# LSTM over windows of three and four nodes: the high halves of the packed inputs are copied by VectorE

## The diff under test

ScalarE's copy takes only the low half (part 1) of the windows. VectorE copies the high half (part 0) after the cell state of the same unit and before its hidden state, once all gates of that unit are done, and counts it in a semaphore of its own, for which TensorE waits as well. To place the copies, the VectorE loops of stages 3 and 4 are unrolled and the last round of stage 2 is taken out of its loop.

```diff
+def units_of_pack(z, it, i):
+
+    p, nb, stream = PERIOD[z], LSTM_BATCHES[z], i % 2
+    return units_before(2 if p == 3 else 4, FIRST_BATCH[z] + it * 2 * nb + stream * nb + nb)
...
-                source = Hv[:, first:first + nb, :, step:step + p * (N // p - 1) + 1:p]
-                target = packed(z, i).rearrange("p (k b w) -> p b k w", k=2, w=N // p)
-                A_.copy(target, source).then_inc(packed_ready, 1)
+                A_.copy(packed(z, i, 1), windows(z, it, stream, step, 1)).then_inc(packed_ready, 1)
...
                                 pe.wait_ge(packed_ready, it * (2 * p) + (packs0[z] + 2 * s + a + 1))
+                                pe.wait_ge(packed_hi_ready, it * (2 * p) + (packs0[z] + 2 * s + a + 1))
...
+                def pack_hi(z_, it, i):
+                    step, stream = divmod(i, 2)
+                    D.tensor_copy(packed(z_, i, 0), windows(z_, it, stream, step, 0)).then_inc(packed_hi_ready, 1)
+
+                def packs_behind_unit(it, a, s_):
+                    u, g, _ = unit_offsets(a, s_)
+                    later = behind.get((z, it, 2 * s_ + a), [])
+                    for z_, it_, i in later:
+                        dve.wait_ge(gate_ready, it * L['gates'] + L['gates0'] + GATES_AHEAD + g + len(gates_of(s_)))
+                        dve.wait_ge(h_ready, units_of_pack(z_, it_, i) + H_AHEAD)
+                        pack_hi(z_, it_, i)
...
                             cell_state(it, a, s_)
+                            packs_behind_unit(it, a, s_)
...
-                elif z < 5:
-                    with dve.Fori(0, L['iters']) as it:
+                elif z == 2:
+                    with dve.Fori(0, L['iters'] - 1) as it:
                         for s_ in range(p):
                             for a in range(2):
                                 cell_state(it, a, s_)
+                                hidden_state(it, a, s_)
+                    for s_ in range(p):
+                        for a in range(2):
+                            cell_state(L['iters'] - 1, a, s_)
+                            packs_behind_unit(L['iters'] - 1, a, s_)
+                            hidden_state(L['iters'] - 1, a, s_)
+                elif z < 5:
+                    for it in range(L['iters']):
+                        for s_ in range(p):
+                            for a in range(2):
+                                cell_state(it, a, s_)
+                                packs_behind_unit(it, a, s_)
                                 hidden_state(it, a, s_)
```

More of the change, by code:

```diff
@@ L267, in build_program @@
         ln_var_ready, ln_std_ready, ln_scales, ln1_done = sem("ln_var_ready"), sem("ln_std_ready"), sem("ln_scales"), sem("ln1_done")
-        low_psum = sem("low_psum")
+        low_psum, packed_hi_ready = sem("low_psum"), sem("packed_hi_ready")
         radius_ready, radius_row = sem("radius_ready"), sem("radius_row")
@@ L1397, in _ @@
                 second_layer_sums(g)
+            behind = packs_behind()
             for z in STAGES:
```

## The program it belongs to

```python
def step(carry, x_t):
    h, c = carry
    g = x_t @ Wih.T + h @ Whh.T + bias
    i, f, gg, o = jnp.split(g, 4, axis=-1)
    c = jax.nn.sigmoid(f) * c + jax.nn.sigmoid(i) * jnp.tanh(gg)
    h = jax.nn.sigmoid(o) * jnp.tanh(c)
    return ((h, c), None)
...
for p in range(1, MAX_SKIP + 1):
    nw = Tv // p
    wins = h[:, :nw * p, :].reshape(Bv * nw, p, Hd)
    last = _lstm_last(Wih[p - 1], Whh[p - 1], bih[p - 1], bhh[p - 1], wins)
    idx = jnp.arange(nw) * p + (p - 1)
    h = h.at[:, idx, :].set(last.reshape(Bv, nw, Hd))
```

## Where the time went without the edit

| | |
|---|---|
| median of three runs | 1296.78 us (1296.38 to 1296.82) |
| the profiled execution | 1297.19 us, span 1295.5 us |
| TensorE busy, of the span | 1117.7 us (86%) |
| VectorE busy | 1053.4 us (81%) |
| ScalarE busy | 827.2 us (64%) |
| copies of L601, period 3 and its last round | 36, from 966.9 us on |
| copies of L601, period 4 | 32, from 1113.2 us on |
| chain that ended last | PE 39%, DVE 38%, ACT 13% |

### Its profile

One profiled execution on the slowest core, in us unless ns is written; L12 is line 12 of the kernel. 1 busy time (PEld: TensorE's weight loads), 2 busy tenths in 40 slices (PEclk: granted clock), 3 DMA queues, 4 the chain that ended last, 5 costly groups with the idle time before them and its releaser, 6 DMA issues.

```text
span 1295.5 us, 20918 instructions
## 1 busy us (share of the span) xinstructions
PE 1117.7 (86%) x5316; PEld 739.6 (57%) x5316; DVE 1053.4 (81%) x4143; ACT 827.2 (64%) x1924; POOL 118.3 (9%) x346
## 2 busy tenths in 40 slices
PE   6889998888756664499999999999999999899997
PEld 5677777777635553288788854433334444445444
DVE  6988888888999998668866568877777787678887
ACT  4555555555356663022377768877779998987883
POOL 4222222222200000022000000000000000000000
PEclk9999999999967666599999999999999999999999
DMA  8300000000000000000000000000000000002114
GB/s 238 98 1 1 1 1 1 2 1 1 1 1 0 1 1 0 1 0 0 0 1 0 0 0 0 0 1 0 0 0 1 0 0 0 1 1 66 49 33 114
DMA packets 23036, 19.93 MB, mean 15 GB/s; under 512 B 788, under 2 KB 17848, under 8 KB 22968
## 3 DMA queue, kind: packets, MB, share of 16 engines
q1 hardware_dynamic: 22968, 19.22, 5.3%
HBM read 10.83 MB, written 8.39 MB: 15 GB/s over the span
## 4 chain that ended last, share of the span: by engine, by line
PE 39%; DVE 38%; ACT 13%; issue 6%; DMA 1%; DVEq 1%; SPq 1%; ACTq 0%; POOL 0%; POOLq 0%
PE bank L650 39%; DVE work L930 15%; ACT work L614 6%; DVE step_cols L930 4%; ACT work L622 3%; DVE work L1144 2%; DVE work L1146 2%; ACT step_cols L485 2%; DVE work L1409 2%; DVE H L1428 1%; DVE work L1415 1%; DVE work L1413 1%; DVE H L930 1%; DMA X<-in_x_dram 1%; DVE work L1428 1%
## 5 line engine op out<-in xcount | busy, mean ns | idle before, releaser
L650 PE MATMUL bank<-work 128*128 128x1 f32 (+46 forms) x1050 | 290.7, 408 | 36.8 <-DVE work L930 24.4
L930 DVE SCALAR_TENSOR_TENSOR work<-work 128x12 f32<-128x12 f32 (+5 forms) x726 | 229.9, 346 | 79.8 <-ACT work L622 75.5
L650 PEld LDWEIGHTS bank<-work 128*128 128x128 f32 x1050 | 241.3, 318 | 87.4 <-DVE work L930 82.9
L614 ACT ACTIVATE work<-bank,bias_cols,sign_tmp 128x512 f32<-128x512 f32 (+2 forms) x364 | 248.3, 761 | 31.2 <-PE bank L650 30.8
L650 PE MATMUL bank<-work,split_weights 128*128 128x512 f16 (+2 forms) x768 | 172.7, 371 | 6.2 <-DVE work L1428 4.3
L650 PEld LDWEIGHTS bank<-work,split_weights 128*128 128x128 f16 x768 | 71.2, 98 | 96.0 <-DVE work L1428 11.5
L622 ACT ACTIVATE work<-work 128x512 f32<-128x512 f32 (+2 forms) x132 | 81.5, 622 | 53.1 <-DVE work L1409 26.6
L650 PE MATMUL bank<-H,split_weights 128*128 x336 | 81.3, 393 | 8.4 <-ACT work L614 6.3
L650 PE MATMUL bank<-H,gate_weights 128*128 x192 | 85.0, 597 | 1.3 <-ACT H L578 1.1
L650 PE MATMUL bank<-normal_turned,split_weights 128*128 128x504 f16 (+1 forms) x396 | 80.6, 355 | 6.5 <-ACT work L614 6.5
L650 PE MATMUL bank<-pack_tile,split_weights 128*128 128x512 f16 x360 | 82.5, 379 | 4.2 <-ACT work L614 4.2
(11 more groups left out here) (318 smaller groups left out, 2115.1 us busy)
## 6 DMA issues: line engine op xcount, KB each, us to landing
out_dram<-X SPq DMA_DIRECT2D x32, 256.0 KB, 2.4
w<-in_L_gnn_W_dram SPq DMA_DIRECT2D x2, 64.0 KB
wg<-in_L_gnn_Wg_dram SPq DMA_DIRECT2D x2, 64.0 KB
X<-in_x_dram SPq DMA_DIRECT2D x8, 0.5 KB, 10.8
adj_s<-in_adj_dram SPq DMA_DIRECT2D x1, 64.0 KB, 2.0
bias_rows<-in_L_gnn_b_dram SPq DMA_DIRECT2D x2, 0.5 KB
bias_rows<-in_L_gnn_bg_dram SPq DMA_DIRECT2D x2, 0.5 KB
bias_rows<-in_L_gnn_bih_dram SPq DMA_DIRECT2D x1, 8.0 KB
```

Of the source, the lines that this page charges most:

```text
L614: A_.activation(unit(gate_slot[a][gi], z), unit(bank[4 * a + gi], z), GATE_FUNC[gi], bias=bias_cols[:, c:c + 1], scale=1.0 if p == 1 else ...
L650: return T.matmul(dst, lhsT, rhs, start=kw.get("start", True), stop=kw.get("stop", True))
L930: return D.scalar_tensor_tensor(dst, in0, scalar, in1, op0, op1)
```

## Measured

Run time stayed within half a per cent, down by 0.42%.

The changed kernel took 1291.62 us (median of six runs, 1290.41 to 1292.05) against 1296.69 us before (1296.35 to 1297.20) in the same comparison: a ratio of 0.9958, 95% interval 0.9948 to 0.9968. It is 5.1 us faster; 1295.8 us had been predicted.

The account below looks back on a forecast made before the run. TensorE's matmuls and VectorE's loop with the tanh were taken to run almost level, the VectorE loop setting a round's end. 1296.8 less 1.0 us from the short stage, other terms cancelling, gave 1295.8 us, range 1292.5 to 1300.5.

Parts of the forecast that it names:

- VectorE's half fits into the tanh window: Periods 3 and 4: VectorE's copy, 0.6 us at stride 3, 0.74 us at stride 4, fits or just about fills 0.69 us.
- The feared overrun: Period 4: copy at 1.0 us overruns by 0.28 us in some 26 units, kernel about 1303 us; slower: chance 0.25.
- Nearly all of ScalarE's win becomes idle time: 66 large copies: ScalarE wins some 0.45 us each, but tanh waits for L1415, so nearly all turns into idle time.
- small savings where the copy ends just after the cell state, and small overruns, cancel: Savings where the copy now ends just after the cell state, and small overruns in period 4, should about cancel.
- A plain gain in the short stage of 168 elements: Four units of the 168-element stage: with VectorE's copy at 0.7 us, the product starts 0.25 us earlier each, 1 us.

## Review

### Why the prediction was wrong

The kernel became 5.1 us faster (ratio 0.9958, 0.9948 to 0.9968); 1.0 us had been forecast, all of it from the short stage of 168 elements. The main cause is the relief of ScalarE in the places where the tanh really stood behind the copy. Counted on top of the written-out loops, it makes 3.5 of the 5.3 us by which the traces differ at the end of the LSTM; the other 1.8 us come from VectorE's written-out loops. Two terms failed. The loops were not counted at all (1.8 us), and the small savings and overruns outside the short stage were said to cancel, where they come to 2.5 us. The short stage itself came out near its 1.0 us, but partly by luck.

Further kernels are named below. In one only the loops were written out and no copy was moved ("the loops alone", 1295.19 us, against 1297.40 us for the kernel before beside it). In two others, with the same loops, only some of the copies were divided. Places are the starts of the tanh in the trace before: stage 3 ends at 1105.87, the short stage at 1122.45.

- **VectorE's half fits into the tanh window: right, and with more room than thought.** Estimated were 0.6 and 0.74 us, from the cost of writing H with a stride; measured are 0.414 and 0.419 us. A strided read of 16-bit numbers did not cost what a strided write costs. The feared overrun, with 1303 us, did not come: 0.36 us of the window stay idle. (Its sum had two slips that changed nothing: 1.0 us in a window of 0.69 us is 0.31 us too long, not 0.28, and the large copies are 62, not 66.)

- **Nearly all of ScalarE's win becomes idle time: right for the rounds of period 3 with 504 elements, wrong elsewhere.** Between the tanhs at 1002.71 and 1105.87 the changed kernel gains 1.29 us and the kernel with the loops alone 1.23 us, so the divided copies add 0.06 us in four rounds. Within each round they do bring the tanh after the second stream's first step forward by 0.31 us (3.45 to 3.14 us), and three units later the interval grows from 4.47 to 4.75 us, because TensorE, busy without a gap (twelve matmuls every 2.55 us in both traces), is not ready: ScalarE's gates there wait 0.53 us for it, where they waited 0.22 us before. The two rows, before and then after:

```profile
1071.32 2.79 ACT L614 ACTIVATE work<-bank,bias_cols,sign_tmp 128x504 f32<-128x504 f32 x4 [0.22 <-PE bank L650]
```

  and of the kernel after:

```profile
1069.51 2.79 ACT L618 ACTIVATE work<-bank,bias_cols,sign_tmp 128x504 f32<-128x504 f32 x4 [0.53 <-PE bank L654]
```

  The lead of 0.31 us is given back. Ahead of these rounds it was not: the tanh at 967.83 had stood behind a copy too, that at 980.74 would stand behind one once the loops are written out, and the divided copies are 0.52 us ahead of the loops alone at 1002.71.

- **The step that failed for period 4: that small savings where the copy ends just after the cell state, and small overruns, cancel.** The prediction took its measure of the tanh from a round's end, where copy and cell state end together. After the second stream's first step they do not: in the rows below the cell state is ready at 1165.83 and the copy ends at 1166.32, so the tanh starts 0.39 us late (1166.22). With the copy divided it starts 0.37 us earlier, and in rounds two to four this is kept: 1.3 us in the changed kernel, and 1.2 us when, besides the loops, the copy was divided behind that one unit of each round alone (1293.99 us, against 1295.19 us for the loops alone). In these rounds TensorE also turns back results of the round before (matmuls with ident), into banks that it gets only when ScalarE has read all gates of the unit. The timeline of the kernel before shows it:

```profile
1165.14 0.69 DVE L1409 TENSOR_TENSOR work<-work 128x512 f32<-128x512 f32 x1
1165.20 1.12 ACT L601 COPY pack_tile<-H 128x1024 f16<-128x1024 f16 x1
1166.22 0.63 ACT L622 ACTIVATE work<-work 128x512 f32<-128x512 f32 x1
1166.75 2.77 ACT L614 ACTIVATE work<-bank,bias_cols,sign_tmp 128x512 f32<-128x512 f32 x4
...
1170.04 2.07 PE L650 MATMUL bank<-ident,H 128*128 128x128 f16 x16
...
1172.00 2.76 PE L650 MATMUL bank<-work,split_weights 128*128 128x512 f16 x12
```

  The same stretch in the timeline of the kernel after:

```profile
1161.21 0.68 DVE L1415 TENSOR_TENSOR work<-work 128x512 f32<-128x512 f32 x1
1161.28 0.66 ACT L605 COPY pack_tile<-H 128x512 f16<-128x512 f16 x1
...
1161.93 0.63 ACT L626 ACTIVATE work<-work 128x512 f32<-128x512 f32 x1
1162.47 2.77 ACT L618 ACTIVATE work<-bank,bias_cols,sign_tmp 128x512 f32<-128x512 f32 x4
...
1166.11 1.73 PE L654 MATMUL bank<-ident,H 128*128 128x128 f16 x16
...
1167.73 2.76 PE L654 MATMUL bank<-work,split_weights 128*128 128x512 f16 x12
```

  The matmuls on the hidden state start 2.48 us after the gates' end before (1169.52 to 1172.00) and 2.49 us after it now (1165.24 to 1167.73), while the 16 turning matmuls shrink from 2.07 to 1.73 us. In the third round it is 2.30 us before and 2.33 us after, in the fourth 2.31 and 2.34 us. So TensorE, busy by the record, is here tied to ScalarE's gates, which stand behind the tanh, which stood behind the copy. In the first round of period 4, which has no such matmuls, an interval grows again (4.56 to 4.86 us), as in period 3. That TensorE follows the gates' end was read from these rows and the program; no run took the turning matmuls away. Nor is it shown why the 16 matmuls take up to 2.07 us here and 1.06 us later in the round.

- **A plain gain in the short stage of 168 elements: the mechanism was right, the price of a unit too small, and the sum right by luck.** Forecast were 0.25 us in each of four units, because VectorE's copy was put at 0.7 us. It takes 0.42 us, and with only three of these copies divided on top of the loops the gain was 0.42 us a unit: the kernel took 1293.67 us, 1.5 us less than with the loops alone. In the changed kernel, where all copies are divided, the four intervals together are 10.65 us against 11.53 us with the loops alone, 0.88 us less, and the whole stage gives 0.99 us. There TensorE is late: it stood at a granted clock of 0.50 (1.2 GHz) from 1107.0 to 1113.9 us (from 1109.8 to 1113.3 us in the kernel before, from 1105.8 to 1112.8 us with the loops alone), and ScalarE's gates wait for it. That the clock is the reason is argued from such rows as this one:

```profile
1112.03 1.77 ACT L618 ACTIVATE work<-bank,bias_cols,sign_tmp 128x168 f32<-128x168 f32 x4 [0.56 <-PE bank L654]
```

  The first six units of period 4, where the tanh had also stood behind a copy (of 1.24 us in the first), give another 0.57 us; they had been left among the small terms that cancel.

- **A term that was missing: the loops.** The prediction read the diff as a change of copies. With VectorE's loops written out and no copy moved, the kernel took 1295.19 us, ratio 0.9982 (0.9973 to 0.9992). At each round's end VectorE had stood 0.14 and 0.11 us longer ahead of its two operations on H, as their address came from the round's number. The row that told of it was at hand: the timeline before has 0.17 us of idle time ahead of L1428 when it writes H, between two operations of one engine, and none ahead of the same operation on a fixed tile.

```profile
1076.46 0.60 DVE L1428 TENSOR_SCALAR H<-work 128x504 f32 x1 [0.17 <-DVE work L930]
```

- **The two parts overlap.** With the copies divided and the first four rounds of stage 3 back in a loop the kernel took 1291.63 us, no slower than the changed one. On the old copies writing out these four rounds brings 1.23 us (in the traces), on the divided ones 0.43 us at the end of stage 3 and 0.14 us at the end of the LSTM. So the split into 3.5 and 1.8 us holds with the loops counted first; with the copies first, these figures would give them more. No run divided the copies and left all loops.

By place, the divided copies add to the written-out loops: 0.52 us up to the first round of stage 3, 0.06 us in the rest of that stage, 0.99 us in the short stage, 0.57 us in the first six units of period 4, 1.35 us after them. That is 3.5 us; all but the 0.99 us had been put at nothing.

### What to carry to other kernels

Where three engines run almost level, a relief is worth what the next few units keep of it: follow one start, such as that of the tanh, through both traces unit by unit, and look at which engine makes an interval grow again. A diff that moves an operation often rewrites a loop too; run the loop's part alone before the gain is given to the move. Idle time of a tenth of a microsecond between two operations of one engine, only where the address depends on the loop, is a cost that can be taken away.

### What the runs showed of the hardware

- A 16-bit copy on VectorE from a source of stride 3 or 4 into a contiguous tile took 0.414 us (504 elements) and 0.419 us (512), but a tensor_scalar with a 16-bit result at stride 4 took 0.742 us against 0.427 us contiguous. Reading with a stride did not cost what writing with it costs; a contiguous 16-bit copy was not measured.
- ScalarE needed 0.623 us for a strided 16-bit copy of 504 elements and 1.061 us for 1008, so halving it wins 0.44 us, not half.
- The copy of 1024 elements took 1.16 to 1.32 us on ScalarE in the short stage and the first three units of period 4 of the kernel before, and 1.12 to 1.15 us later. Why was not looked into.
- In a loop, an operation of VectorE on an address from the round's number started 0.11 to 0.14 us later than in written-out code; with another such operation (the copy) put before the wait for the tanh, the first of these gaps was gone and the second was not.
- TensorE's granted clock was 0.50 (1.2 GHz) for 6.9 us around the short stage of the changed kernel and for 3.5 us in that of the kernel before. Before it fell TensorE had just been idle for 1.75 us in the one and 1.80 us in the other. Twelve matmuls of 168 columns took 1.89 us at this clock and 1.03 us at full clock.
